# First and third LayerNorm's rows transposed in 32x32 blocks by VectorE and placed by DMA in a fused macaron layer

### Which function is being tuned?

```python
x = x + 0.5 * ffn(layernorm(x))      # first LayerNorm
x = x + attn(layernorm(x))           # second LayerNorm
x = x + 0.5 * ffn(layernorm(x))      # third LayerNorm, same weights as the first

def ffn(h):
    return h @ W + b + h @ (up_aux @ (lora_up @ (lora_down @ down_aux)))

def attn(h):                         # H=16 heads, 4 key/value heads, D=64, convolutions of 4 taps
    q = l2norm(short_conv(h @ Wq.T)); k = l2norm(short_conv(h @ Wk.T)); v = short_conv(h @ Wv.T)
    beta = sigmoid(h @ Wbeta.T + b_beta)
    gk = -exp(A_log) * softplus(h @ Wgk.T + dt_bias)
    for t in range(T):               # gated delta rule, a 64x64 state S per head
        S = S * exp(gk[t])
        S = S + beta[t] * k[t] (v[t] - k[t] S)
        o[t] = q[t] S * D**-0.5
    return (rmsnorm(o) * silu(h @ Wgate.T)) @ Wproj.T
```

### Which lines change?

The first and third LayerNorm's tiles no longer pass through TensorE. ScalarE writes the normalized row in another column order (`normalize_blocks`), VectorE transposes its 32x32 blocks in one instruction into `hx`, one DMA stores `hx` to a scratch tensor in HBM (`park`, `park3`), and four DMAs load it back with the blocks in place (`h1T`, `h3T`). FFN matmuls read it as the stationary operand with a step of 8 elements (16 bytes) between columns. ScalarE's two copies of `TR` fall away. The first LayerNorm is made one period earlier (tile a+2); the third one's second half of statistics moves to the end of its period, and its normalization, transpose and the second FFN to the next period (tile a-4). x has 8 buffers in place of 6, `th` one in place of two, and `hb3` shares `hb2`'s memory. At the start, x's first tile and the bias are loaded ahead of the last four weight tiles.

```diff
-XB = 6
+XB = 8
...
+    park3 = nc.dram_tensor("park3", [128, C], BF16, kind="Internal").ap()
+    park = nc.dram_tensor("park", [128, C], BF16, kind="Internal").ap()
     out_d = nc.dram_tensor("out", [T, C], F32, kind="ExternalOutput").ap()
...
-        hb = {k: sb("hb" + k, [128, C], BF16) for k in "123"}
-        hT = {k: sb("hT" + k, [128, 8, 128], BF16) for k in "123"}
+        hb = {k: sb("hb" + k, [128, C], BF16) for k in "12"}
+        hb["3"] = hb["2"]
+        hT = {k: sb("hT" + k, [128, 8, 128], BF16)[:, :, :] for k in "2"}
+        h1T = sb("h1T", [128, C], BF16)
+        h3T = sb("h3T", [128, C], BF16)
+        hT["1"] = h1T[:, :].rearrange("q (m c) -> q c m", c=8)
+        hT["3"] = h3T[:, :].rearrange("q (m c) -> q c m", c=8)
+        hx = sb("hx", [128, C], BF16)
         st = {k: sb("st" + k, [128, 12], F32) for k in "123"}
         mv = {k: sb("mv" + k, [128, 2], F32) for k in "123"}
...
-        th = [sb(f"th{i}", [128, 512], F32) for i in range(2)]
+        th = sb("th", [128, 512], F32)
...
-        PERIODS = range(-1, NT + 4)
+        PERIODS = range(-2, NT + 5)
         DENSE = [("kv", 0), ("q0", 0), ("wp0", -3), ("ckv", 0), ("wp1", -3), ("q1", 0), ("cq0", 0), ("f10", 1),
-                 ("f11", 1), ("cq1", 0), ("g0", 0), ("f20", -3), ("g1", 0), ("f21", -3)]
+                 ("f11", 1), ("cq1", 0), ("g0", 0), ("f20", -4), ("g1", 0), ("f21", -4)]
...
                 if live(s):
                     e.wait_ge(s_U, 2 * s + 2)
                     s_second(s, 1)
-                if live(n1):
-                    e.wait_ge(s_z, upto(a))
-                    e.wait_ge(s_hb["1"], upto(n1))
-                    transposes("1", n1)
                 if live(q):
                     e.wait_ge(s_EE, 6 * q + 5)
                     e.wait_ge(s_St, 5 * q + 3)
...
-                    e.wait_ge(s_hT["1"], upto(n1))
+                    e.wait_ge(s_get, 64 * upto(n1))
                     token_major("f10", n1, hT["1"], wf, 0)
...
-                    e.wait_ge(s_hT["1"], upto(n1))
...
-                if live(w):
-                    e.wait_ge(s_hT["3"], upto(w - 1))
-                    e.wait_ge(s_kvt, upto(a))
-                    e.wait_ge(s_hb["3"], upto(w))
-                    transposes("3", w)
...
-                if live(w):
-                    e.wait_ge(s_hT["3"], upto(w))
-                    token_major("f20", w, hT["3"], wf, 0)
+                if live(w - 1):
+                    e.wait_ge(s_get3, 64 * w)
+                    token_major("f20", w - 1, hT["3"], wf, 0)
...
+            def turn_blocks(n):
+
+                e.wait_ge(s_hb["1"], upto(n))
+                e.wait_ge(s_put, 16 * n)
+                e.wait_ge(s_put3, 16 * upto(n - 6))
+                e.transpose(out=hx[:, :].rearrange("q (j a c) -> q j c a", j=4, c=8),
+                            in_=hb["1"][:, :].rearrange("q (j c b) -> q j c b", j=4, c=8)).then_inc(s_hx, 1)
+
+            def turn_blocks_third(n):
+
+                e.wait_ge(s_hb["3"], upto(n))
+                e.wait_ge(s_put, 16 * upto(n + 5))
+                e.wait_ge(s_put3, 16 * n)
+                e.transpose(out=hx[:, :].rearrange("q (j a c) -> q j c a", j=4, c=8),
+                            in_=hb["3"][:, :].rearrange("q (j c b) -> q j c b", j=4, c=8)).then_inc(s_hx3, 1)
...
                                        in1=D[b][:, :], op0=Alu.add, op1=Alu.mult).then_inc(s_dfree[b], 1)
+                e.drain().then_inc(s_gate, 1)
...
-                    e.wait_ge(ldx[n1 % XB], 16 * (n1 // XB + 1))
-                    for nh in range(2):
-                        e.bn_stats(out=st["1"][:, nh * 6:(nh + 1) * 6], in_=xr[n1 % XB][:, nh * 512:(nh + 1) * 512])
-                    stats("1", n1)
+                if live(n2) and n2 >= 2:
+                    first_stats(n2)
...
                     t_of(s, 0)
                 softplus(a, 2)
+                if live(w - 1):
+                    turn_blocks_third(w - 1)
                 if live(s):
                     u_of(s, 1)
...
                     s_level(q, 5)
                 softplus(a, 9)
-                if live(w):
-                    e.drain()
-                    e.bn_stats(out=st["3"][:, 6:12], in_=xr[w % XB][:, 512:1024])
-                    softplus(a, 10)
-                    stats("3", w)
-                else:
-                    softplus(a, 10)
+                if live(n2) and n2 != 1:
+                    turn_blocks(n2)
+                softplus(a, 10)
...
                 if live(w):
-                    e.wait_ge(s_hb["3"], upto(w))
-                    residual("f20", w, 0)
+                    e.drain()
+                    e.bn_stats(out=st["3"][:, 6:12], in_=xr[w % XB][:, 512:1024])
+                if live(w - 1):
+                    residual("f20", w - 1, 0)
+                if live(w):
+                    stats("3", w)
...
-                if live(w):
-                    residual("f21", w, 1)
+                if live(w - 1):
+                    residual("f21", w - 1, 1)
...
+            def normalize_blocks(k, n):
+
+                e.wait_ge(s_rs[k], upto(n))
+                if k == "1":
+                    e.wait_ge(s_hx, upto(n - 1))
+                else:
+                    e.wait_ge(s_hx3, upto(n - 1))
+                    e.wait_ge(s_tr["2"], upto(n + 4))
+                e.activation(out=hb[k][:, :].rearrange("q (j c b) -> q c j b", j=4, c=8),
+                             in_=xr[n % XB][:, :].rearrange("q (c j b) -> q c j b", j=4, c=8), func=Act.Identity,
+                             scale=rs[k][:, 1:2], bias=rs[k][:, 2:3]).then_inc(s_hb[k], 1)
+
             def normalize(k, n):
+                e.wait_ge(s_hx3, upto(n - 5))
...
+                e.wait_ge(s_gate, 2 * n + nh)
+                e.activation(out=th[:, :], in_=D[b][:, :], func=Act.Tanh, scale=0.5).then_inc(s_th, 1)
...
                     e.activation(out=ey[:, :], in_=za[:, :], func=Act.Exp, scale=-1.0).then_inc(s_zact, 1)
+                if live(w - 1):
+                    normalize_blocks("3", w - 1)
                 if live(q):
                     ee_of(q, 2)
...
-                if live(n1):
-                    normalize("1", n1)
+                if live(n2) and n2 != 1:
+                    normalize_blocks("1", n2)
...
-                if live(n1):
-                    evict_hT("1", n1)
...
-                if live(w):
-                    normalize("3", w)
...
-                if live(w):
-                    evict_hT("3", w)
...
+                if live(w - 1):
+                    rstd("3", w - 1)
...
+                if cb == 3:
+                    load_x(0)
+                    e.dma_start(out=brow[:, :], in_=dr["ffn_b"][:, :]).then_inc(ldb, 16)
+
+            def put_blocks(n):
+                e.wait_ge(s_hx, upto(n))
+                e.wait_ge(s_get, 64 * n)
+                e.dma_start(out=park[:, :], in_=hx[:, :]).then_inc(s_put, 16)
+
+            def get_blocks(n):
+
+                e.wait_ge(s_put, 16 * (n + 1))
+                if n > 0:
+                    e.wait_ge(s_dfull[bank_of("f11", n - 1)], nth("f11", n - 1) + 1)
+                for j in range(4):
+                    e.dma_start(out=h1T[32 * j:32 * (j + 1), :].rearrange("b (i w) -> b i w", i=4),
+                                in_=park[:, j * 256:(j + 1) * 256].rearrange("(i b) w -> b i w", i=4)).then_inc(s_get, 16)
...
+            e.wait_ge(s_init, 1)
+            put_blocks(0)
+            get_blocks(0)
             e.wait_ge(s_wf, 16)
-            e.wait_ge(s_init, 1)
             for p in PERIODS:
-                a, n1, n2, w = p, p + 1, p + 2, p - 3
+                a, n1, n2, n3, w = p, p + 1, p + 2, p + 3, p - 3
+                if live(n1) and n1 > 0:
+                    get_blocks(n1)
                 if live(a):
                     spread_taps("ckv", a, 8, 1)
                     spread_taps("cq0", a, 0, 2)
                 if live(w - 1):
-                    e.wait_ge(s_xo, w)
-                    e.dma_start(out=out_d[(w - 1) * TL:w * TL, :], in_=xr[(w - 1) % XB][:, :]).then_inc(
-                        stored[(w - 1) % XB], 16)
-                if live(n2):
-                    if n2 >= XB:
-                        e.wait_ge(stored[n2 % XB], 16 * (n2 // XB))
-                    elif n2 >= 2:
-                        e.wait_ge(s_hb["1"], upto(n1))
-                    load_x(n2)
+                    e.wait_ge(s_hx3, w)
+                    if w >= 2:
+                        e.wait_ge(s_get3, 64 * (w - 1))
+                    e.dma_start(out=park3[:, :], in_=hx[:, :]).then_inc(s_put3, 16)
+                if live(w - 2):
+                    e.wait_ge(s_xo, w - 1)
+                    e.dma_start(out=out_d[(w - 2) * TL:(w - 1) * TL, :], in_=xr[(w - 2) % XB][:, :]).then_inc(
+                        stored[(w - 2) % XB], 16)
+                if live(n3):
+                    if n3 >= XB:
+                        e.wait_ge(stored[n3 % XB], 16 * (n3 // XB))
+                    elif n3 >= 2:
```

(103 more changed lines are left out.)

### Where does the old version spend its time?

How to read it: one execution, slowest core, us unless ns; L and a number is a source line. 1 busy time by engine, 2 the same in 40 slices (tenths; PEclk the granted TensorE clock), 3 DMA queues, 4 the chain that set the end, 5 groups by cost and what they waited for, 6 DMA issues and landing times.

```text
span 2117.8 us, 85972 instructions; the slowest of 8 cores (2106.4 to 2117.8 us)
## 1 busy us (share of the span) xinstructions
PE 2017.9 (95%) x30996; PEld 1421.3 (67%) x30996; DVE 1467.2 (69%) x4044; ACT 1110.8 (52%) x2242; POOL 1328.9 (63%) x1748
## 2 busy tenths in 40 slices
PE   3689999999999999999999999999999999999985
PEld 0566776677777667677767767776776676666752
DVE  4357777777777777777777777777777777777753
ACT  0445555555555555555555555555555555555531
POOL 2356676667667666666766766676676666666653
PEclk9789999999999999999999999999999999999998
DMA  9322212211221221222122122112212211211210
GB/s 206 79 52 63 68 48 68 72 58 53 73 64 49 70 73 47 63 73 62 49 73 69 47 66 73 58 53 73 68 47 69 72 57 54 73 58 53 63 37 30
DMA packets 85260, 136.71 MB, mean 65 GB/s; under 512 B 16602, under 2 KB 65754, under 8 KB 84464
## 3 DMA queue, kind: packets, MB, share of 16 engines
q1 hardware_dynamic: 81888, 123.42, 20.0%
q0 software_dynamic: 2096, 7.67, 2.3%
q10 hardware_dynamic: 864, 0.13, 0.0%
HBM read 53.80 MB, written 33.55 MB: 41 GB/s over the span
## 4 chain that ended last, share of the span: by engine, by line
PE 88%; DMA 4%; issue 2%; SPq 2%; DVE 2%; ACT 1%; POOL 1%; DVEq 0%; ACTq 0%; POOLq 0%
PE D L316 30%; PE D L325 27%; PE PP L402 5%; PE D L339 5%; PE TR L346 4%; PE PP L412 2%; DMA taps<-raw 2%; PE O L445 2%; PE O L473 2%; DMA brow<-ffn_b 2%; PE SB L441 1%; SPq L1167 1%; PE O L459 1%; PE SB L453 1%; PE PP L369 1%
## 5 line engine op out<-in xcount | busy, mean ns | idle before, releaser
L316 PE MATMUL D<-wf,hT 128*128 128x512 bf16 x2048 | 489.6, 383 | 3.0 <-ACT hT L914 2.7
L909 ACT ACTIVATE hb<-xr,rs 128x1024 bf16<-128x1024 f32 x192 | 237.8, 1239 | 158.8 <-POOL rs L1054 158.5
L316 PEld LDWEIGHTS D<-wf,hT 128*128 128x128 bf16 x2048 | 186.0, 98 | 198.5 <-issue 11.0
L1048 POOL TENSOR_SCALAR rs<-mv 128x1 f32<-128x1 f32 x192 | 43.2, 225 | 395.9 <-DVE mv L658 395.7
L919 ACT ACTIVATE raw<-D 128x512 bf16<-128x512 f32 x192 | 114.7, 597 | 270.9 <-PE D L325 270.7
L325 PE MATMUL D<-hT,wq 128*128 128x128 bf16 x4096 | 255.6, 221 | 0.0
L325 PE MATMUL D<-hT,wg 128*128 128x128 bf16 x4096 | 250.9, 220 | 2.4 <-DVE gate L677 2.0
L325 PEld LDWEIGHTS D<-hT,wg 128*128 128x128 bf16 x4096 | 231.1, 98 | 31.7 <-issue 26.1
L316 PE MATMUL D<-wp,og 128*128 128x512 bf16 x1024 | 243.8, 381 | 2.6 <-DVE xr L664 0.2
L325 PEld LDWEIGHTS D<-hT,wq 128*128 128x128 bf16 x4096 | 233.7, 99 | 5.2
L664 DVE TENSOR_TENSOR xr<-xr,D 128x512 f32<-128x512 f32 x256 | 173.7, 679 | 66.0 <-PE D L316 65.8
(11 more groups left out here) (165 smaller groups left out, 4461.0 us busy)
## 6 DMA issues: line engine op xcount, KB each, us to landing
xr<-x SPq DMA_DIRECT2D x64, 512.0 KB, 3.6
out<-xr SPq DMA_DIRECT2D x64, 512.0 KB, 2.8
taps<-raw SPq DMA_DIRECT2D x384, 65.5 KB, 2.0
taps<-raw SPq DMA_DIRECT2D x384, 65.4 KB, 2.1
xr<-ffn_WT SPq DMA_DIRECT2D x5, 512.0 KB, 11.5
wq<-wqT POOLq DMA_DIRECT2D x1, 2048.0 KB, 28.7
wg<-wgT POOLq DMA_DIRECT2D x1, 2048.0 KB, 40.2
wp<-wpT POOLq DMA_DIRECT2D x8, 256.0 KB, 7.2
```

The source lines that it names most:

```text
L316: i = e.matmul(out=D[b][:, :], lhsT=act_T[:, cb, :], rhs=w[:, cb * C + nh * 512: cb * C + (nh + 1) * 512], start=(cb == 0), stop=(cb == 7))
L909: e.activation(out=hb[k][:, :], in_=xr[n % XB][:, :], func=Act.Identity, scale=rs[k][:, 1:2], bias=rs[k][:, 2:3]).then_inc(s_hb[k], 1)
```

### What were the times without the change?

| what | value |
|---|---|
| time, median of 3 | 2119.22 us (2116.51 to 2337.05) |
| profiled execution | 2119.4 us, span of its slowest core 2117.8 us |
| spans of the 8 cores | 2106.4 to 2117.8 us, granted clock 0.982 to 0.985 |
| PE busy | 2017.9 us, 95% (30996 matmuls) |
| DVE busy | 1467.2 us, 69% |
| ACT busy | 1110.8 us, 52% |
| POOL busy | 1328.9 us, 63% |
| chain that ended last | PE 88%, DMA 4%, issue 2%, SPq 2%, DVE 2%, ACT 1% |
| PE in 500 to 2000 us | 1491.8 us busy of 1500, granted clock 1.00 |
| HBM read, written | 53.80 MB, 33.55 MB |

### What happened to the run time?

The edit cost 32.9% of the run time.

The time went from 2117.86 us (median of 4) to 2811.22 us (2810.73 to 2823.7): the ratio is 1.329, with a 95% interval of 1.324 to 1.334.

What follows compares the result with a forecast made beforehand. TensorE, busy all but 0.5% of steady periods, was taken as the bound: removing transposes gave near 2050 us, and three waits of 1.1 to 1.5 us per period returned that gain or slightly more. Forecast 2124 us, range 2062 to 2178.

Steps and rivals of the forecast that it cites:

- what leaves TensorE: Two groups of eight transposes per steady period, 0.54 us each: 1.08 us, about 67 us over 62 periods.
- three small waits: New TensorE waits at level 2, level 4 and the last convolution's taps, together 1.1 to 1.5 us per period.
- VectorE's two transposes: The first and third LayerNorm's block transposes on VectorE, taken as hidden, with no duration given.
- the strided weight loads: FFN weight loads on TensorE, taken as hidden behind the 512-column matmuls, with no cost given.
- Level 2's wait for ScalarE: Third normalization before the copy feeding level 2: 0.58 us slack against 1.24 us new work, TensorE waits some 0.7 us.
- Level 4's wait for VectorE: At level 4 TensorE arrives earlier than VectorE's ES is ready and waits 0.2 to 0.4 us per period.
- The wait for the last convolution's taps: Taps already come just in time; TensorE arrives 0.54 us sooner and waits 0.2 to 0.4 us per period.
- the trip through HBM: Store and reload of the normalized tile, exposed once at the end of the run, about 5 us by estimate.
- an early load of x: Earlier load of x at the start, said to give back about as much as the HBM trip's 5 us.

### Why was the prediction wrong?

**The main cause.** The kernel became 33% slower because the two VectorE transposes take 4.7 and 4.8 us each, in an engine whose order of work is fixed and on which TensorE waits several times a period. With both replaced by copies of 0.4 us and everything else of the change kept, the kernel took 2226 us (the mean of 2222.4 and 2229.1) instead of 2811: they account for 585 of the 693 us, 84% of the loss.

**The step that failed.** The forecast was 2124 us (2062 to 2178): what leaves TensorE was to be made up for by three small waits, and nothing else was to cost. It said that "VectorE's two transposes and the strided weight loads I take as hidden behind idle time and behind the 512-column matmuls". So the transposes stood in the sum at nothing, with no duration, and no row of the kernel before has such an instruction. It takes 4.7 us: with dense reads and writes the same transpose took 1.23 us and the kernel 2251 us; with writes in steps of 4 bytes 1.33 us; with reads in steps of 16 bytes 2.00 us. The change writes bf16 elements 16 bytes apart, so that the FFN can load its weights from rows that a DMA moves in pieces of 512 bytes. That pattern, not the transpose, costs 3.5 of the 4.7 us. The Trainium skill's page "SBUF — State Buffer" (Specifications (TRN2)) says that SBUF has lines of 16 bytes, that two hits in a line are needed for full bandwidth and that going on to a new line has a price. The step of 4 bytes (four elements in a line) at 1.33 us and that of 16 bytes (one element in a line) at 4.71 us agree with it; that the same step costs 0.8 us in reading and 3.5 us in writing is what these runs add. The Trainium skill's page "VectorE: DVE Perf Modes" (The three transpose paths) gives 311 ns for 128x128 bf16 on VectorE. Eight times that, an estimated 2.5 us, is twice the 1.23 us measured for a dense 128x1024, so the figure must not be multiplied by the size. The two dense times (0.71 us for 512 elements a partition, fp32, and 1.23 us for 1024, bf16) fit an estimated 0.19 us an instruction and 1.0 ns an element, which gives 0.32 us for 128: for its own size the figure agrees with these rows, though no run here has a transpose of 128x128.

**How VectorE's work became 10 us a period.** VectorE idled 8.6 us a period before, but in pieces of at most 1.8 us, most of them waits for TensorE's results. The third LayerNorm's transpose stands ahead of U, which before was ready only 0.3 us ahead of its use:

```profile
1031.73 0.43 DVE L697 TENSOR_TENSOR U<-SB,bb 64x256 bf16<-64x256 f32 x1 [0.97 <-PE SB L441]
```

```profile
1032.45 0.25 PE L453 MATMUL SB<-U,Kd 64*64 64x64 bf16 x4
```

Now TensorE waits 3.8 us for it. The first LayerNorm's transpose stands ahead of the decay terms and the first residual: 1.5 us of wait for the residual, 1.1 us for GpSimd's `cc`, which comes behind the decay terms there. Behind the long waits TensorE's clock is granted lower: 0.57 in the 6 us after the wait for U, so that eight matmuls take 3.52 instead of 1.90 us. The same stretch, 500 to 1500 us, before the change, with copies and after it (us, then busy PE, PEld, DVE, ACT, POOL, granted clock, DMA share, GB/s):

```profile
500.00:1500.00 1000.00, 996.07 (x15608) 704.60 (x15606) 724.77 (x2002) 558.40 (x1133) 662.17 (x869) 1.00 0.22 63
```

```profile
500.00:1500.00 1000.00, 934.59 (x14428) 691.64 (x14428) 740.49 (x1967) 475.56 (x1016) 632.49 (x833) 1.00 0.32 91
```

```profile
500.00:1500.00 1000.00, 815.22 (x11177) 586.66 (x11176) 777.88 (x1529) 368.69 (x788) 484.44 (x641) 0.88 0.25 72
```

With copies and with transposes TensorE has the same matmuls. A period of 32.23 us became 41.20: 5.5 us more of idle time and 3.5 us more of busy time, in which the granted clock is 0.88 instead of 0.99 to 1.00. The small waits of the run with copies, the longest 2.0 us, left the clock there. With only the third one's transpose kept the kernel took 2552 us: one costs 326 us, the other 260. Shorter work costs less than its length: against the copies, the dense transposes gave VectorE 1.1 us more work a period and cost 0.55 us, those with reads of 16-byte and writes of 4-byte steps 2.5 us and cost 1.8 us; the one kept transpose gave it 4.3 us and cost 4.9 us, both 8.7 us and cost 9.0 us.

**What was right.** Transposes leave TensorE (1536 become 512); the forecast put that at 1.08 us a period, and with copies TensorE's busy time is 0.92 us a period shorter. And the forecast's three small waits all exist, as the run with copies shows, where the long ones are gone. Level 2's wait for ScalarE was put at 0.7 us and measured 0.86; moving the third normalization to where ScalarE idled took it away and 56 us with it. Level 4's wait for VectorE was put at 0.2 to 0.4 us and measured 0.29. The wait for the last convolution's taps was put at 0.2 to 0.4 us and measured 0.64: mis-sized. These taps are issued right behind the four loads of `h3T`, and their four issues took 3.4 us in the one period looked at; what part of the wait comes from that was not isolated. A fourth, 0.25 us, mostly for the residual ahead of the output projection's second half, was not in the sum. Together they are 2.1 us against the forecast's 1.1 to 1.5. So even with copies of 0.4 us in the transposes' place the change would have lost, and by more than the range allowed: 2226 us against 2117 on the same chip.

**The ends.** The forecast let the trip through HBM stand bare once at the end, for about 5 us, and an early load of x pay for it at the start. No row of the kernel before shows the 5 us. With copies the trip, from the issue of the store to the first matmul that reads its rows, took 5.8 and 6.0 us, and it stands bare twice, in waits of 6.1 and 9.8 us. From the last `bg` group to the end it is 14 us more with copies, 34 us more with the transposes. At the start the early load gave 3.5 us: the first normalization begins at 30.8 instead of 34.3 us. But then the first tile's store to HBM took 18.8 us and its four loads 6.5 us, while the weights were being loaded (the DMA share from 37 to 56 us is 1.0, against 0.25 in the steady part, where the store takes 2.1 us); that the weights' loads are what held it was not tested. So the first FFN begins 26 us and the first `bg` group 25 us later than before.

**The strided weight loads** were rightly taken as hidden: one takes 143 ns instead of 98, and eight matmuls with them 1.90 to 1.95 us instead of 1.89 to 1.90.

### What carries over to other kernels?

An instruction that no row has must not be left without a price: its operation, its element size and above all the byte step of its reads and writes have to be priced, and where nothing shows that price the range has to hold the bad case. Work taken off the busiest engine is won only if the engine that takes it has idle time in one piece at that place; in an engine with a fixed order, several short waits are no room for a long instruction. A wait of some 4 us on TensorE cost more than its length here, because the granted clock was lower behind it.

### What did the runs show of the hardware?

The same VectorE transpose of 128x1024 bf16 in 32x32 blocks, by pattern (median):

| reads | writes | us |
|---|---|---|
| dense | dense | 1.23 |
| dense | step of 4 bytes | 1.33 |
| step of 16 bytes | dense | 2.00 |
| dense | step of 16 bytes | 4.71, 4.80 |
| dense | step of 16 bytes, 128x256 | 1.31 |

As 128x512 fp32 over the same bytes, dense, it takes 0.71 us, so dense it goes by elements more than by bytes: an estimated 0.19 us an instruction and 1.0 ns an element of a partition, from these two. With writes in steps of 16 bytes the whole tile and the quarter give an estimated 0.17 us and 4.4 ns. A dense copy of the tile takes 0.41 to 0.43 us. A step of 16 bytes costs far more in writing than in reading: 3.5 us against 0.8.
